# One adaLN layer on eight cores: LoRA factors loaded in blocks of 1,024 rows, and a PSUM tile each for quantized weights and attention weights

**Profile.** The page is one execution under the profiler, slowest core; times in us unless marked ns, Lnnn a source line. Parts: engine busy times, 40 slices in busy tenths (PEclk is TensorE's granted clock), DMA queues, the critical chain, the costliest instruction groups (busy, mean ns, idle before and its releaser), DMA issues.

```text
span 3124.7 us, 24979 instructions; the slowest of 8 cores (3103.8 to 3124.7 us)
## 1 busy us (share of the span) xinstructions
PE 1704.0 (55%) x7994; PEld 759.1 (24%) x7994; DVE 1001.1 (32%) x1773; ACT 763.2 (24%) x1325; POOL 432.8 (14%) x585
## 2 busy tenths in 40 slices
PE   3520040426666646445656555555641976959598
PEld 1110010112222322222222222222220332323233
DVE  3410243334444552444343444434331010020201
ACT  2310001042222231333332333333222203032130
POOL 0001222213333110111111112212110000000000
PEclk9955585757787877777777777777775997979799
DMA  4500424232222220111121222212114322122230
GB/s 145 180 6 5 141 84 131 81 118 68 68 69 68 73 71 24 44 75 71 61 75 58 58 64 74 71 61 74 58 63 141 95 68 68 54 64 71 68 95 28
DMA packets 92297, 233.40 MB, mean 75 GB/s; under 512 B 25380, under 2 KB 25509, under 8 KB 92152
## 3 DMA queue, kind: packets, MB, share of 16 engines
q1 hardware_dynamic: 65000, 160.33, 16.8%
q0 software_dynamic: 27168, 71.47, 6.4%
HBM read 193.85 MB, written 37.88 MB: 74 GB/s over the span
## 4 chain that ended last, share of the span: by engine, by line
PE 37%; DMA 20%; DVE 15%; issue 11%; ACT 10%; POOL 4%; SPq 1%; DVEq 1%; ACTq 0%; POOLq 0%
PE pE L1404 8%; PE pO L1446 7%; DMA amst<-wpj_in 7%; PE pO L1198 5%; PE pE L1101 5%; PE pE L1126 4%; ACT h_stage L729 3%; DVE qkf L960 3%; DMA wm<-wmod_in 2%; POOL qt L936 2%; DMA q_stg<-q_sc 2%; PE pE L742 2%; DVE amx L621 2%; DMA bfcT_sc<-lora 2%; ACT qkf L930 2%
## 5 line engine op out<-in xcount | busy, mean ns | idle before, releaser
L936 POOL TENSOR_TENSOR qt<-qt,qkf 128x1024 f32<-128x1024 f32 x64 | 149.8, 2341 | 943.1 <-ACT qkf L930 915.0
L1404 PE MATMUL pE<-h,wfcst 128*128 128x512 bf16 x1024 | 244.9, 382 | 3.7 <-DVE lora L1384 3.7
L1446 PE MATMUL pO<-wpj_sb,hid 128*128 128x512 bf16 x1024 | 226.4, 379 | 15.8 <-DVE outb L1462 12.1
L1101 PE MATMUL pE<-ak_fm,q_stg 128*128 128x512 bf16 x512 | 144.5, 452 | 152.7 <-DMA q_stg<-q_sc 144.9
L1198 PE MATMUL pO<-u_tm,alphaT 128*128 128x512 bf16 x512 | 150.0, 465 | 22.3 <-DVE alphaT L1077 22.3
L621 DVE TENSOR_REDUCE amx<-amst 128x1 f32<-128x256 f32 x256 | 106.8, 417 | 164.9 <-DMA amst<-wpj_in 103.0
L930 ACT ACTIVATE qkf<-qki 128x512 f32<-128x512 int32 x128 | 80.5, 629 | 314.3 <-DVE qki L927 314.3
L742 PE MATMUL pE<-h_stage,wkaT 128*128 128x512 bf16 x512 | 129.5, 420 | 30.3 <-ACT h_stage L729 30.3
L1069 PE MATMUL pT<-idb,alphaA 128*128 128x128 bf16 x256 | 29.5, 288 | 205.4 <-DVE qbf L1011 199.5
L1446 PEld LDWEIGHTS pO<-wpj_sb,hid 128*128 128x128 bf16 x1024 | 97.7, 98 | 137.9 <-issue 24.5
L1419 ACT ACTIVATE hid<-pE,bfc_col 128x512 bf16<-128x512 f32 x128 | 88.0, 688 | 176.4 <-PE pE L1412 176.3
(11 more groups left out here) (187 smaller groups left out, 2577.6 us busy)
## 6 DMA issues: line engine op xcount, KB each, us to landing
wfcst<-wfcq_sc SPq DMA_DIRECT2D x128, 256.0 KB, 2.5
wm<-wmod_in SPq DMA_DIRECT2D x32, 768.0 KB, 4.4
x_st<-x_in SPq DMA_DIRECT2D x48, 512.0 KB, 3.5
amst<-wfc_in POOLq DMA_DIRECT2D x128, 128.0 KB, 2.4
amst<-wpj_in POOLq DMA_DIRECT2D x128, 128.0 KB, 2.4
wst<-wfc_in SPq DMA_DIRECT2D x32, 512.0 KB, 3.3
wst<-wpj_in SPq DMA_DIRECT2D x32, 512.0 KB, 5.2
wfcq_sc<-qbf POOLq DMA_DIRECT2D x32, 256.0 KB, 2.3
```

The lines of the kernel that those rows point to most:

```text
L936: t_dd = em("gpsimd", lambda e, qt=qt, qkf=qkf: e.tensor_tensor(out=qt[:], in0=qt[:], in1=qkf[:], op=OP.subtract), waits=[("s", t_kf)], in ...
L1101: t_eA = em("tensor", lambda e, oc=oc, jb=jb, p=p: e.matmul(out=s.pE[:, jb * 512:(jb + 1) * 512], lhsT=s.q_stage[p][:, oc * 128:(oc + 1) * ...
L1404: t_mm = em("tensor", lambda e, ic=ic, oc=oc, p=p, sl=sl: e.matmul(out=s.pE[:, sl * 512:(sl + 1) * 512], lhsT=wfcst[p][:, ic * 128:(ic + 1 ...
L1446: t_mm = em("tensor", lambda e, tt=tt, vc=vc, hc=hc: e.matmul(out=s.pO[:, vc * 512:(vc + 1) * 512], lhsT=hid[:, hc * 512 + tt * 128:hc * 5 ...
```

**Old kernel.**

| what | value |
|---|---|
| time, median of 2 runs (lowest to highest) | 3197.68 us (3125.47 to 3269.9) |
| time of the profiled execution | 3126.26 us |
| its span on the slowest core | 3124.7 us |
| spans of the 8 cores | 3103.8 to 3124.7 us |
| set-up, 195 to 226 us: TensorE / VectorE / ScalarE busy | 6.43 / 4.67 / 2.78 us |
| set-up, 226 to 317 us: TensorE / VectorE / ScalarE busy | 8.22 / 6.58 / 6.69 us |
| attention, 1250 to 2300 us: TensorE / VectorE / ScalarE busy | 576.26 / 435.23 / 352.51 us |

**Task.**

```python
def fake_quant_weight(w):                      # symmetric, per tensor, 8 bits
    scale = max(abs(w)) / 127
    return clip(round(w / scale), -128, 127) * scale

def qat_lora_linear(x, W, b, A, B):            # rank 16
    return x @ fake_quant_weight(W).T + b + 2.0 * ((x @ A.T) @ B.T)

def attn(h):                                   # x: (4, 4096, 1024)
    k, q, v = h @ Wk.T, h @ Wq.T, h @ Wv.T
    alpha = softmax(q @ (k @ Wa.T).T)
    return alpha @ (v @ Wb.T)

def ffn(h):                                    # W_fc: (4096, 1024), W_proj: (1024, 4096)
    h = gelu(qat_lora_linear(h, W_fc, b_fc, A_fc, B_fc))
    return qat_lora_linear(h, W_proj, b_proj, A_proj, B_proj)

mod = silu(c) @ wmod                           # six rows of 1024: sa, ca, ga, sb, cb, gb
x = x + ga * attn(layernorm(x) * (1 + ca) + sa)
x = x + gb * ffn(layernorm(x) * (1 + cb) + sb)
```

**Modification.** B_proj is loaded by one transfer, 8 blocks side by side in the free dimension, cast once and transposed 8 times. B_fc passes in 4 rounds of 8 blocks, with two buffers for the loaded and cast rows, 8 transposes into pT1, one copy of 16 x 1024 and one store of 16 x 1024; its load has semaphores of its own. In attention the tiles of the quantization are transposed into pT0 only, and the two groups of alpha into pT1 only. The buffers amst are declared earlier, which moves them and the two tiles after them to other addresses.

```diff
--- before.py
+++ after.py
@@ -112,6 +112,7 @@
         self.x_st0 = sb("x_st0", [128, 1024], F32)
         self.xnb = sb("xnb", [128, 1024], BF16)
         self.trash = sb("trash", [128, 1024], F32)
+        self.amst = [sb("amst%d" % i, [128, 256], F32, right=True) for i in range(2)]
         self.stats = sb("stats", [128, 32], F32)
         self.amx = sb("amx", [128, 8], F32)
         self.afcT = sb("afcT", [128, NCH * R], BF16)
@@ -136,7 +137,6 @@
 
         self.ak_fm = sb("ak_fm", [128, NCH * S], BF16, right=True)
         self.u_tm = sb("u_tm", [128, 32 * 1024], BF16, right=True)
-        self.amst = [sb("amst%d" % i, [128, 256], F32, right=True) for i in range(2)]
         self.schi = self.u_tm[0:1, 6144:7168]
         self.sclo = self.u_tm[0:1, 7168:8192]
         self.l16b = self.u_tm[:, 8192:9216]
@@ -342,20 +342,20 @@
             t_apjT = em("vector", lambda e, pc=pc: e.tensor_copy(
                 out=s.apjT[:, pc * 128:(pc + 1) * 128], in_=s.pT0[:, 0:128]),
                 waits=[("t", t_tr2)], inc="v")
+        t_d = em("sync", lambda e: e.dma_start(
+            out=s.l16a[:, 0:128].rearrange("p (j c) -> p j c", c=16),
+            in_=s.bpjB_in.rearrange("(j p) c -> p j c", p=128)),
+            waits=[("s", t_cast), ("t", t_tr2), ("v", t_apjT)], inc="d_l16")
+        t_cast2 = em("scalar", lambda e: e.activation(
+            out=s.l16b[:, 0:128], in_=s.l16a[:, 0:128], func=AF.Copy),
+            waits=[("d_l16", t_d)], inc="s")
         t_bt = None
-        t_cast2 = 0
         for dc in range(NCH):
-            t_d = em("sync", lambda e, dc=dc: e.dma_start(
-                out=s.l16a[:, 0:16], in_=s.bpjB_in[dc * 128:(dc + 1) * 128, :]),
-                waits=[("s", t_cast2 or t_cast), ("t", t_bt or t_tr2),
-                       ("v", t_apjT)], inc="d_l16")
-            t_cast2 = em("scalar", lambda e: e.activation(
-                out=s.l16b[:, 0:16], in_=s.l16a[:, 0:16], func=AF.Copy),
-                waits=[("d_l16", t_d)], inc="s")
             t_bt = em("tensor", lambda e, dc=dc: e.transpose(
-                out=s.pT1[0:16, dc * 128:(dc + 1) * 128], in_=s.l16b[:, 0:16],
+                out=s.pT1[0:16, dc * 128:(dc + 1) * 128],
+                in_=s.l16b[:, dc * 16:(dc + 1) * 16],
                 identity=s.idb[:, :]),
-                waits=[("s", t_cast2)], inc="t")
+                waits=[("s", t_cast2)], inc="t" if dc == NCH - 1 else None)
         t_bp0 = em("vector", lambda e: e.tensor_copy(out=s.bpjT[:],
                                                      in_=s.pT1[0:16, 0:1024]),
                    waits=[("t", t_bt)], inc="v")
@@ -375,25 +375,38 @@
                                               ("v", t_bb)])
         self.t_gabc = t_gabc
         self.ga_bc = s.trash
+        l16c = s.u_tm[:, 9216:10240]
         t_pc = 0
-        t_cast3 = 0
-        t_bt3 = 0
-        for ot in range(32):
-            t_d = em("sync", lambda e, ot=ot: e.dma_start(
-                out=s.l16a[:, 0:16], in_=s.bfcB_in[ot * 128:(ot + 1) * 128, :]),
-                waits=[("s", t_cast3 or t_cast2), ("t", t_bt3 or t_bt)], inc="d_l16")
-            t_cast3 = em("scalar", lambda e: e.activation(
-                out=s.l16b[:, 0:16], in_=s.l16a[:, 0:16], func=AF.Copy),
-                waits=[("d_l16", t_d)], inc="s")
-            t_bt3 = em("tensor", lambda e: e.transpose(
-                out=s.pT1[0:16, 0:128], in_=s.l16b[:, 0:16], identity=s.idb[:, :]),
-                waits=[("s", t_cast3), ("d_lr1", t_pc)], inc="t")
-            t_ev2 = em("vector", lambda e: e.tensor_copy(out=s.lora1[0:16, 0:128],
-                                                         in_=s.pT1[0:16, 0:128]),
-                       waits=[("t", t_bt3)], inc="v")
-            t_pc = em("gpsimd", lambda e, ot=ot: e.dma_start(
-                out=s.bfcT_hbm[0:16, ot * 128:(ot + 1) * 128],
-                in_=s.lora1[0:16, 0:128]),
+        t_cast3 = [0, 0]
+        t_bt3 = [t_bt, t_bt]
+        t_ev2 = 0
+        for b in range(4):
+            rb = b % 2
+            t_d = em("sync", lambda e, b=b, rb=rb: e.dma_start(
+                out=s.l16a[:, 128 + rb * 128:128 + (rb + 1) * 128]
+                .rearrange("p (j c) -> p j c", c=16),
+                in_=s.bfcB_in[b * 1024:(b + 1) * 1024, :]
+                .rearrange("(j p) c -> p j c", p=128)),
+                waits=[("s", t_cast3[rb] or t_cast2)], inc="d_lb%d" % rb)
+            t_cast3[rb] = em("scalar", lambda e, rb=rb: e.activation(
+                out=s.l16b[:, 128 + rb * 128:128 + (rb + 1) * 128],
+                in_=s.l16a[:, 128 + rb * 128:128 + (rb + 1) * 128], func=AF.Copy),
+                waits=[("d_lb%d" % rb, t_d), ("t", t_bt3[rb])], inc="s")
+            t_tr3 = None
+            for j in range(8):
+                t_tr3 = em("tensor", lambda e, j=j, rb=rb: e.transpose(
+                    out=s.pT1[0:16, j * 128:(j + 1) * 128],
+                    in_=s.l16b[:, 128 + rb * 128 + j * 16:128 + rb * 128 + (j + 1) * 16],
+                    identity=s.idb[:, :]),
+                    waits=[("s", t_cast3[rb]), ("v", t_ev2)],
+                    inc="t" if j == 7 else None)
+            t_bt3[rb] = t_tr3
+            t_ev2 = em("vector", lambda e: e.tensor_copy(out=l16c[0:16, 0:1024],
+                                                         in_=s.pT1[0:16, 0:1024]),
+                       waits=[("t", t_tr3), ("d_lr1", t_pc)], inc="v")
+            t_pc = em("gpsimd", lambda e, b=b: e.dma_start(
+                out=s.bfcT_hbm[0:16, b * 1024:(b + 1) * 1024],
+                in_=l16c[0:16, 0:1024]),
                 waits=[("v", t_ev2)], inc="d_lr1")
         self.t_ph1_end = dict(self.cnt)
 
@@ -997,9 +1010,9 @@
         em, s = self.em, self
         st = self._qstate
         pp = idx % 5
-        pT = (s.pT0, s.pT1)[idx % 2]
+        pT = s.pT0
         t_b = st["qb"][pp]
-        qq = idx % 2
+        qq = 0
         t_tr = None
         for j in range(8):
             t_tr = em("tensor", lambda e, j=j, pT=pT, pp=pp: e.transpose(
@@ -1061,8 +1074,8 @@
             evs = []
             t_tr = None
             for grp in range(2):
-                pp = grp
-                pT = (s.pT0, s.pT1)[pp]
+                pp = 1
+                pT = s.pT1
                 for j in range(8):
                     jb = grp * 8 + j
                     t_tr = em("tensor", lambda e, jb=jb, j=j, pT=pT, alpha=alpha:
```

**Estimate beforehand.** The prediction took the set-up's chain of waits to move the end directly: 3126 us, less 94 saved there, plus 10 lost in attention, about 3042. It forecast 3044 us, range 3020 to 3078.

**Effect.** New time over old: 0.9753, so faster.

| | before | after |
|---|---|---|
| time, median (lowest to highest) | 3133.57 us (3125.47 to 3269.9), 10 runs | 3070.23 us (3048.65 to 3165.8), 11 runs |
| ratio after / before | | 0.9753, 95% interval 0.9727 to 0.9778 |
| time of the profiled execution | 3126.26 us | 3047.74 us |
| its spans, 8 cores | 3103.8 to 3124.7 us | 3033.2 to 3046.2 us |

A forecast was written before the change was run, and what follows sets the result against it.

The forecast's parts named there:

- the set-up saves 94 us: In the set-up, loading B_proj at once saves 14 us and passing B_fc in four rounds about 80, together 94.
- B_proj was forecast at 5 us: In the set-up, one load (2.9 us), a cast (0.3) and eight transposes (1.01) make B_proj ready in about 5 us.
- a store's 2.9 had stood in for it: For B_proj's load of 1,024 pieces, the nearest measured row was a store of 1,024 256-byte pieces, landing in 2.9 us.
- a round of B_fc at 2.9: In the set-up, each of four B_fc rounds takes some 2.9 us with waits, so 12 us instead of 91.
- eight times the pieces in a load would cost eight times as much: Set-up rival: a 1,024-piece load costs 12.4 us, saving only some 52; kernel ends at 3084 us; chance within 2% 0.21.
- a round is bounded by evacuation and store: In B_fc's rounds, loads run ahead; evacuation (0.68 us) and store (about 2) set the pace.
- the second group of the transposes of attention weights (alpha) waits for the first group's copy: In attention, both alpha groups share pT1, so the second group's transposes wait, losing about 0.65 us per iteration on TensorE's path.
- the single PSUM tile of the quantized weights costs little: In attention, the quantized tiles' transposes in pT0 alone already stand behind VectorE's queue, so little is lost; no size given.
- The term for attention: In attention, sharing pT1 between the alpha groups loses 10 us in all.
- in each of 15 iterations: In attention, the loss of about 0.65 us was counted 15 times, giving 10 us.

**Why the prediction was right, and where its sum was off.**

The forecast was 3044 us in a range of 3020 to 3078, by a sum of 3126 - 94 + 10, which gives 3042; the profiled execution took 3047.74, and the ratio of 0.9753 is a gain of 2.5%. That the sum came within 6 us is in part luck: attention, folding and projections took some 7 us more than it had, and the start of the kernel, which the change does not touch, was 2 us shorter in this execution.

The main cause is the chain of small transfers in the set-up. In the kernel before, 8 loads of B_proj and 32 stores of B_fc stood one behind another, each with its wait for landing, and the next stage's first load stood behind the last. With 1 load and 4 stores the stretch from the first load of B_proj to the first load of Wk fell from 119.9 to 26.7 us, 93.2 us. With the set-up changed alone, and attention as before, the set-up took 26.6 us and the kernel 0.9714 of the time before.

Point by point:

- That the set-up saves 94 us held: 93.2. Of its parts, B_proj was forecast at 5 us and took 4.7 (its load 2.3, where a store's 2.9 had stood in for it), a round of B_fc at 2.9 and took 3.14, of which the store is 1.8.
- That eight times the pieces in a load would cost eight times as much, which would have left no clear change, did not come: loads of 1,024 pieces of 64 bytes landed in 2.3 to 2.4 us, against 1.5 to 1.6 for 128.
- That a round is bounded by evacuation and store, with loads running ahead, held, but the forecast did not say what the runs showed: most of the gain needs both batchings. With the loads batched and the stores not, B_fc took 90.9 us, as before (2.82 us a block). With the stores batched and the loads not, it took 77.6 us, because the chain of load, cast and transpose (2.44 us a block), hidden behind the stores until then, became the path. With both it is 11.5 us. Of the 79.4 us, the loads alone bring nothing and the stores alone 13.3.
- That the second group of the transposes of attention weights (alpha) waits for the first group's copy in the shared PSUM tile, about 0.65 us for each tile of query rows, held: from the copy of the quantized tile to the product with the values 2.79 us became 3.39. That the single PSUM tile of the quantized weights costs little held too: with those in one tile, and the two alpha groups in two, attention took 1084.0 us, against 1083.2 before and 1096.7 in the changed kernel. That kernel as a whole was no faster than the changed one (3047.27 us in the profiled execution, against 3047.74), because its other stages were longer there, for a reason that is not known.
- The term for attention was too small, 10 us for a measured 13.5. The step that fell short is the count, "in each of 15 iterations": from the first score matmul to the last tile's scores against the first half of the keys core 3 lost 10.1 us (1015.0 to 1025.1), but it lost 3.1 more from there to the end of the stage, most of it in the last tile, which the sum left out. There three groups of transposes run one behind another through the one PSUM tile, and the second and the third each wait 0.94 us for the copy of the one before: from the first of them to the product with the values it took 5.86 us instead of 3.91. The rest of the 3.1 us lies in the groups just before them.
- Folding and projections, which the change does not touch in their work, took 2.3 and 1.4 us more; the sum had nothing for them. Moving the amst buffers is not the reason: with the address of before the changed kernel's folding took 366.9 us, with the new address the kernel before took 363.9. What the reason is stays open.

On transfers, the Trainium skill (DMA: Bandwidth & Descriptors, section Anatomy of one DMA) says that a transfer issued by GpSimd has a fixed cost of about 2.0 us, mostly the wait for the receipt of its last byte, plus its bytes at 436 GB/s. The stores of B_fc, which GpSimd issues, agree that the fixed part rules: 4 KB landed in 1.6 us and 32 KB in 1.8, with some 0.5 us of issue ahead of each in the chain. The loads go through another queue (SP), for which that section gives no cost: there 56 KB more, in pieces of 64 bytes, cost about 0.8 us.

On the shared tile, the Trainium skill (Perfetto Trace Analysis, section Optimizing Tensor Performance) advises that independent groups of matmuls rotate through different PSUM banks, so that one group's evacuation overlaps the next group. The traces agree for groups of transposes: 0.94 us of wait for a group that follows another at once into one tile, and 13 us of attention regained when the two groups had a tile each.

**What to carry to other kernels.**

Where a stage is a chain of small transfers, count the round trips and not the bytes, on both sides of the block: the longer chain hides the shorter one, so that here batched loads alone gained nothing, batched stores alone 13.3 us and both together 79.4. If a choice has to be made which work gets two PSUM tiles, give them to the groups that follow each other at once on the path; work whose copy stands in a long queue on another engine anyway could do with one here.

**What the runs showed that had not been expected.**

- Loads of 128 and of 1,024 pieces of 64 bytes lie close together: 1.5 to 1.6 us and 2.3 to 2.4 us to landing.
- All six kernels with a shortened or partly batched set-up had a folding stage of 365.4 to 370.0 us (medians of the cores), the two kernels with the old set-up 363.1 and 363.9, though its instructions are the same. The difference goes with the new set-up and not with the buffers' address, but each kernel's stages come from one execution, and single cores overlap (359.9 to 367.3 us in the kernel before, 363.4 to 370.8 in the changed one); no run was made to find its cause.
